# A selective-scan layer on eight cores: half of the b products go to GpSimd, the gating product goes to VectorE

## The diff under test

The product that makes `b` is given to GpSimd for odd blocks and stays on VectorE for even ones. The product with `silu(z)` in `em_yfin` moves from GpSimd to VectorE. Nothing else differs; the dependencies follow from the tiles that each operation reads and writes.

```diff
@@ em_scan_hs
             for j in js:
                 ai = j % NRING
-                kb.emit(dve, lambda e, j=j, ai=ai, sb_i=sb_i, colsS=colsS: e.tensor_mul(
+                beng = dve if j % 2 == 0 else pool
+                kb.emit(beng, lambda e, j=j, ai=ai, sb_i=sb_i, colsS=colsS: e.tensor_mul(
                     b_t[ai][:, 0:colsS], wv[j][:, 0:colsS], bcrep[sb_i][:, 0:colsS]),
                     reads=(t_wv[j], t_bcr[sb_i]), writes=(t_b[ai],))
@@ em_yfin
         for j in range(NJ):
-            kb.emit(pool, lambda e, j=j, base2=base2, colsS=colsS: e.tensor_mul(
+            kb.emit(dve, lambda e, j=j, base2=base2, colsS=colsS: e.tensor_mul(
                 y_t[j][:, 0:colsS], y_t[j][:, 0:colsS],
                 sz_buf[j][:, base2:base2 + colsS]),
                 reads=(t_sz[j], t_y[j]), writes=(t_y[j],))
```

## What the kernel has to compute

```python
def selective_scan(u, delta, Bm, Cm, A):          # D_INNER = 2048, D_STATE = 16
    def step(h, t):
        delta_t, B_t, C_t, u_t = t
        dA = jnp.exp(delta_t[:, :, None] * A[None, :, :])
        dBu = delta_t[:, :, None] * B_t[:, None, :] * u_t[:, :, None]
        h = dA * h + dBu
        return h, jnp.einsum('bds,bs->bd', h, C_t)
    ...
xn = layernorm(x)                                  # x: 16 x 2048 x 1024
xz = (xn - mean(xn)) @ W_in
xi, z = split(xz, 2)
xi = silu(depthwise_conv4(xi) + conv_b)
Bm, Cm = split(xi @ W_x, 2)
delta = softplus(xi @ W_dt + b_dt)
y = selective_scan(xi, delta, Bm, Cm, A) + xi * D
s = (y * silu(z)) @ W_out + xn
g = silu(xn @ (ternary(W) * alpha).T + bias)
out = x + s * g
```

## Baseline

| | |
|---|---|
| time, median of 3 | 13824.38 us (13808.67 to 13834.13) |
| profiled execution, its own time | 13817.34 us |
| its span, slowest core | 13815.8 us |
| spans of the eight cores | 13698.5 to 13815.8 us |
| DVE (VectorE) busy | 9464.4 us, 69% |
| PE (TensorE) busy | 6179.4 us, 45% |
| POOL (GpSimd) busy | 4596.7 us, 33% |
| ACT (ScalarE) busy | 3668.6 us, 27% |
| chain that ended last, by engine | DVE 30%, DMA 22%, issue 17%, PE 15%, ACT 8%, POOL 5% |

### One profiled run, no edit

One profiled execution on the slowest core, in us unless ns is written; L12 is line 12 of the kernel. 1 busy time (PEld: TensorE's weight loads), 2 busy tenths in 40 slices (PEclk: granted clock), 3 DMA queues, 4 the chain that ended last, 5 costly groups with the idle time before them and its releaser, 6 DMA issues.

```text
span 13815.8 us, 162207 instructions; the slowest of 8 cores (13698.5 to 13815.8 us)
## 1 busy us (share of the span) xinstructions
PE 6179.4 (45%) x24948; PEld 2646.2 (19%) x24948; DVE 9464.4 (69%) x16709; ACT 3668.6 (27%) x7711; POOL 4596.7 (33%) x6678
## 2 busy tenths in 40 slices
PE   0002635545463645445452644545463545545344
PEld 0001212212121212122221221212121212212222
DVE  0112687777777777777666777777787777877676
ACT  0110323222232323232222323223232323222232
POOL 0111333333333424333332433333242424333333
PEclk9999767766776867676775767777786867777676
DMA  4332212212121212122121222212121212212111
GB/s 104 89 93 69 73 35 71 63 57 59 54 77 41 83 49 71 53 61 63 51 66 31 79 58 61 62 54 69 49 81 43 80 49 68 63 58 63 45 54 49
DMA packets 857707, 861.74 MB, mean 62 GB/s; under 512 B 126049, under 2 KB 814434, under 8 KB 856418
## 3 DMA queue, kind: packets, MB, share of 16 engines
q1 hardware_dynamic: 834594, 790.51, 20.2%
q0 software_dynamic: 22080, 60.84, 1.6%
HBM read 789.05 MB, written 77.59 MB: 63 GB/s over the span
## 4 chain that ended last, share of the span: by engine, by line
DVE 30%; DMA 22%; issue 17%; PE 15%; ACT 8%; POOL 5%; SPq 2%; DVEq 1%; another core or an unknown queue 1%; POOLq 0%; ACTq 0%
DVE h_rg L968 8%; PE ps L479 7%; DVE cmm L979 6%; DMA wbl<-win_l 5%; DMA wbl<-wdt_l 5%; PE ps L484 4%; DVE yy L984 3%; DVE cacc L762 3%; ACT aa L952 3%; DVE bb L961 2%; POOL cmm L979 2%; POOL yy L984 2%; DMA brw<-bc_sb 1%; DMA win_h<-ybf 1%; DMA wbl<-wout_l 1%
## 5 line engine op out<-in xcount | busy, mean ns | idle before, releaser
L979 POOL TENSOR_TENSOR cmm<-h_rg,bcr 128x256 f32<-128x256 f32 (+2 forms) x2048 | 1564.1, 764 | 6279.6 <-ACT aa L952 3556.7
L968 DVE TENSOR_TENSOR_SCAN h_rg<-aa,carries,bb 128x256 f32<-128x256 f32 (+2 forms) x4096 | 3112.6, 823 | 410.1 <-ACT aa L952 307.3
L952 ACT ACTIVATE aa<-dl,acol_sb 128x256 f32<-128x256 f32 (+2 forms) x4096 | 1912.4, 504 | 1603.8 <-DVE h_rg L968 1451.9
L479 PE MATMUL ps<-xihl,wbh 128*128 128x512 bf16 x4096 | 1777.5, 455 | 706.5 <-DMA wbh<-win_h 311.3
L479 PE MATMUL ps<-xfhl,wbh 128*128 128x512 bf16 (+1 forms) x3584 | 1446.2, 429 | 1184.9 <-DVE dl L527 882.4
L984 POOL TENSOR_TENSOR yy<-yy,cmm 128x256 f32<-128x256 f32 (+2 forms) x2048 | 1688.8, 825 | 296.1 <-POOL cmm L979 3.5
L979 DVE TENSOR_TENSOR cmm<-h_rg,bcr 128x256 f32<-128x256 f32 (+2 forms) x2048 | 1674.6, 818 | 109.9 <-DVE yy L984 4.2
L961 DVE TENSOR_TENSOR bb<-wvv,bcr 128x256 f32<-128x256 f32 (+2 forms) x4096 | 1522.7, 434 | 80.7 <-ACT bcr L907 67.2
L484 PE MATMUL ps<-xihl,wbl 128*128 128x256 bf16 x4096 | 1288.9, 315 | 276.8 <-DMA wbl<-win_l 271.0
L984 DVE TENSOR_TENSOR yy<-yy,cmm 128x256 f32<-128x256 f32 (+2 forms) x2048 | 1172.3, 572 | 221.2 <-DVE cmm L979 10.1
L907 ACT COPY bcr<-ps 128x512 f32<-128x512 f32 (+1 forms) x448 | 258.9, 584 | 3790.2 <-POOL carries L940 2112.2
(11 more groups left out here) (132 smaller groups left out, 7804.8 us busy)
## 6 DMA issues: line engine op xcount, KB each, us to landing
wbh<-win_h SPq DMA_DIRECT2D x1024, 128.0 KB, 2.4
wbl<-win_l SPq DMA_DIRECT2D x1024, 128.0 KB, 2.7
wbh<-wdt_h SPq DMA_DIRECT2D x1024, 128.0 KB, 2.3
wbl<-wdt_l SPq DMA_DIRECT2D x1024, 128.0 KB, 2.5
wbh<-wout_h SPq DMA_DIRECT2D x512, 128.0 KB, 2.2
wbl<-wout_l SPq DMA_DIRECT2D x512, 128.0 KB, 2.2
wbh<-wtT_scr SPq DMA_DIRECT2D x256, 128.0 KB, 2.1
x_tm<-w_in SPq DMA_DIRECT2D x64, 256.0 KB, 2.9
```

What stands on the lines that cost most here:

```text
L479: return e.matmul(pacc(gi)[0:rows, 0:2 * colsS], whi_ap, rhs, start=first, stop=False, skip_group_check=True)
L952: kb.emit(act, lambda e, j=j, s=s, ai=ai, colsS=colsS: e.activation(a_t[ai][:, 0:colsS], delta[j][:, 0:colsS], AF.Exp, bias=0.0, scale=aco ...
L968: e.tensor_tensor_scan(hslot(j)[:, 0:colsS], a_t[ai][:, 0:colsS], b_t[ai][:, 0:colsS], carries.ap()[:, cidx:cidx + 1], ALU.mult, ALU.add),
L979: e.tensor_mul(cm_t[ci][:, 0:colsS], hslot(j)[:, 0:colsS], bcrep[sb_i][:, coff:coff + colsS]),
```

## Expected

The prediction took the kernel to be bound by VectorE inside a scan window. Its terms, +50 us for steady groups, +150 for queue waits and about -30 for the gating product, summed to +170 us: 13,990 us, range 13,720 to 14,260.

## Timing with the edit

Change in run time: +1.8%.

The changed kernel takes 14072.38 us (median of 8, 14052.23 to 14095.62) against 13830.91 us (median of 8, 13808.67 to 13846.45) for the kernel before. The ratio is 1.0176, 95% interval 1.0165 to 1.0187: slower by 241 us.

What follows compares the result with a forecast made beforehand.

Steps and rivals of the forecast that it cites:

- The steady group: Repeating four-column group in a scan window: 0.67 us saved against 0.8 us contention, so unchanged or 0.1 us longer; +50 us.
- the contention at 0.8 us: Beside VectorE's last addition and b products: two GpSimd products stretch about two VectorE operations from 0.34 to 0.75 us.
- 1024 groups: All groups, 64 in each of 16 steps: the steady loss applied to every one, +50 us in sum.
- The waits for GpSimd's queue: Second scan, at delta evacuations, gate product, output transfers and prefill: waits 2 to 4 us, some five times a step, +150 us.
- The gating product: Product moved to VectorE: 12.74 us a step leave GpSimd, VectorE takes 16 x 0.35 us, casts lose contention; about -30 us.
- The other side: GpSimd's b products slide beside the scans, the group saves 0.3 us, time 13,600 us; chance of faster 0.23.
- the 0.17 us that were assumed: Scans beside GpSimd work: sharing stretches each by only 0.17 us, from four taking 3.67 us instead of 3.01.

## Afterwards

### Why the prediction was right in its direction and too low by a third of the loss

**Main cause.** Two of VectorE's four b products per group were given to GpSimd, and a product on GpSimd costs VectorE more time than the product itself. The measure is the steady group, the median distance from one group's first scan to the next one's where no work of the other layers lies between. With the products taken off VectorE and made by nobody it is 6.59 us and the kernel takes 13550 us. With them on VectorE it is 7.25 us and 13831 us (13853 us beside the experiments); on GpSimd 7.60 us and 14072 us. So VectorE makes a product in 0.33 us, and loses 0.51 us when GpSimd makes it. Giving GpSimd two such products more, to a tile that nobody reads, made the group 1.03 us longer (8.28 us) and the kernel 601 us slower, with nothing of VectorE's waiting for them. GpSimd memsets of the same total length in the same place left the group at 7.25 us and the kernel at 13832 us. VectorE's products, additions and scans read two or three tensors in SBUF, and it is GpSimd's reads beside them that hold them up (a memset lacks the arithmetic too, and no run separates the two). The Trainium skill, "SBUF — State Buffer", section "Who interferes with whom", says that a VectorE instruction with two SBUF inputs contends with a GpSimd instruction that reads SBUF, and not with one that only writes it; the products (1.03 us) against the memsets (0) show both halves.

**The steady group: right mechanism, wrong size.** The prediction put the saving at 0.67 us and the contention at 0.8 us, and took "stays the same or loses 0.1 us", +50 us in all. Its own two figures differ by 0.13 us, which over 1024 groups would have been 136 us. The saving was 0.67 us as said, and the price 1.01 us, so a steady group lost 0.35 us. The failing step was to stretch two operations by 0.41 us each, from 0.34 to 0.75. The addition beside the first product grew by 0.49 us (0.42 to 0.91), and VectorE's two remaining b products took 1.20 us where 0.67 would do: 0.53 more. The number was already in the trace of before: the last addition of a step, with the gating product of GpSimd beside it, took 0.91 us.

```profile
5978.81 0.91 DVE L984 TENSOR_TENSOR yy<-yy,cmm 128x256 f32<-128x256 f32 x1
```

**1024 groups: waits take up part of the loss.** The prediction multiplied by all groups. The 496 even groups from the third on lost 203 us together (0.35 us x 496 is 174, the rest below). The 496 odd groups, behind most of which pieces of the other layers come, took 7164 us against 7154: there VectorE waits for TensorE and ScalarE, and shorter waits gave back in some what was lost in others. The same holds for a gain: leaving out the products saved 0.67 us in a steady group and 303 us in all, which is some 450 groups' worth out of 1024 (some 485, if the 22 us of the gating product are added back), while VectorE's three largest waits for TensorE grew from 927 to 1010 us.

**The waits for GpSimd's queue: one of five places.** The prediction expected the second scan to wait 2 to 4 us some five times a step, +150 us (its own figures make 160 to 320). It waits 2.33 us in the first group, where GpSimd has its prefill additions ahead of the products; VectorE's wait on GpSimd's b products is 41.9 us in all, 16 times (14 in a first group), and the first groups cost 40 us more in all. At the delta evacuations, where the prediction let VectorE run ahead, the scans wait for ScalarE's exponentials with and without the change; only at two of them in the whole run did GpSimd's product end last. In the rows below of the kernel after, VectorE and then GpSimd, the scans wait 4.13 us for the exponentials, and GpSimd has begun its products 1.15 us before the scans start.

```profile
6204.85 1.28 DVE L962 TENSOR_TENSOR bb<-wvv,bcr 128x256 f32<-128x256 f32 x2
6210.26 3.07 DVE L969 TENSOR_TENSOR_SCAN h_rg<-aa,carries,bb 128x256 f32<-128x256 f32 x4 [4.13 <-ACT aa L952]
```

```profile
6209.11 1.41 POOL L962 TENSOR_TENSOR bb<-wvv,bcr 128x256 f32<-128x256 f32 x2
```

Behind an output transfer the scan waits for the carry copy, ahead of GpSimd's b products. Those then run beside the scans and stretch them. The row of VectorE in the kernel after:

```profile
6452.55 4.07 DVE L969 TENSOR_TENSOR_SCAN h_rg<-aa,carries,bb 128x256 f32<-128x256 f32 x4 [2.69 <-POOL carries L940]
```

That is 4.07 us for four scans that take 3.00 in a steady group. Such groups (the 31st and 33rd of each step) took 273 us against 234 before, 39 us, of which 11 (0.35 us x 32) are the steady loss. It is contention and not a wait.

**The gating product: wrong sign.** The prediction had the move to VectorE earn 30 us, by counting 0.35 us for the product and relief on all 16 casts. Alone, it made the kernel 0.16% slower (interval 0.05 to 0.28%), 22 us. The product takes 0.52 us of VectorE's time, and relief comes in half of the blocks only, as GpSimd was through its 16 products in 12.74 us of the 19.33. The stage is 20.80 us now.

**How near the sum came is in part luck.** The prediction's +170 us are +50, +150 and -30. Measured, the even groups lost 203 us, the waits on GpSimd's products were 42 us, and the gating product cost 22 us. No term came near its part: a loss per group that was too small and waits that were too many made up for each other.

**The other side.** That GpSimd's products would slide beside the scans and save 0.3 us a group did not happen: they start with VectorE's last addition. Nor does a scan suffer as little as the 0.17 us that were assumed. That figure spread 0.66 us over four scans, but GpSimd's additions, which began at 6056.12 and took 5.71 us, ended during the second. Put beside the scans on purpose, each product still cost 0.35 to 0.38 us, more than the 0.33 us that it saves, and the kernel took 1.0069 times the time before.

### What to carry to other kernels

Before half of a busy engine's elementwise work goes to an idle one, read from the trace what the busy engine's own instructions take while the idle one works beside them: here 0.91 us against 0.42. If the stretch per moved instruction is longer than the instruction (0.51 against 0.33 us), idle GpSimd time is not free time. And do not multiply a change per group by all groups: where the busy engine waits for another one, the wait takes up part of a loss as of a gain (0.67 us a group was worth 303 us here, and not 690).

### What the runs showed of the hardware

- Contention between VectorE and GpSimd came with GpSimd products and additions, which read SBUF, and not with GpSimd being busy or writing: 1.6 us of GpSimd products beside VectorE cost it 1.03 us, 1.6 us of GpSimd memsets nothing.
- A GpSimd product of 128 x 256 f32 is recorded with 0.71 to 1.11 us in the kernel after and held VectorE up for about 0.51 us beside products and additions and 0.35 to 0.38 us beside scans. The same page of the Trainium skill, section "SBUF: two separate sides", says that of the two instructions the one that starts first gets the shared pair of ports for its whole length and the other fully blocks. The rows bear that out only in part. Read singly, VectorE's addition begins 0.09 us behind GpSimd's first product and ends 0.28 us after it, which looks like a block. But where the two engines take turns for long, one GpSimd product and one VectorE instruction take 0.80 us together (16 products in 12.74 us before), and one after the other they would take about 1.02 us (0.68 and 0.34 us from start to start), so part of their lengths does overlap.
- The hold goes both ways: of the two GpSimd products in the steady group after, the first takes 0.72 us and the second, with VectorE's instruction between, 0.90 us.
- A cast from f32 to bf16 with one SBUF input is held up too: 0.29 us alone, 0.81 us beside GpSimd's products. Section "Who interferes with whom" of the same page of the Trainium skill names casts among what can take the shared pair, and the rows agree.
